# A two-layer language-model tower: copied rows by way of DRAM in the recurrent stage, H stored group by group, and later constants loaded after the gathers

**Trace summary.** How to read it: one execution, slowest core, us unless ns; L and a number is a source line. 1 busy time by engine, 2 the same in 40 slices (tenths; PEclk the granted TensorE clock), 3 DMA queues, 4 the chain that set the end, 5 groups by cost and what they waited for, 6 DMA issues and landing times. The chain is left out here.

```text
span 1345.7 us, 22868 instructions
## 1 busy us (share of the span) xinstructions
PE 1134.2 (84%) x7544; PEld 649.1 (48%) x7544; DVE 718.3 (53%) x1270; ACT 687.5 (51%) x1351; POOL 268.7 (20%) x460
## 2 busy tenths in 40 slices
PE   3789999999974999675348999999998983799992
PEld 2453333333363888531225333333336562688882
DVE  2688888888463000165467888888861137000003
ACT  3457777777831333145035777777784221333330
POOL 4232110011002344210012311111101000344431
PEclk9999999999985999888568999999999996799997
DMA  7033222222013566402213222222201012466665
GB/s 111 6 43 37 37 36 33 31 32 36 2 47 105 170 194 198 129 0 31 34 47 48 29 34 37 36 36 36 35 3 37 0 43 70 149 190 198 182 187 164
DMA packets 63411, 96.60 MB, mean 72 GB/s; under 512 B 21220, under 2 KB 41444, under 8 KB 63092
## 3 DMA queue, kind: packets, MB, share of 16 engines
q1 hardware_dynamic: 56308, 81.90, 27.8%
q0 software_dynamic: 7040, 13.90, 3.8%
HBM read 61.98 MB, written 13.04 MB: 56 GB/s over the span
## 5 line engine op out<-in xcount | busy, mean ns | idle before, releaser
L689 DVE TENSOR_REDUCE arena<-PS 128x1 f32<-128x1024 f32 x384 | 453.3, 1214 | 63.3 <-PE PS L535 63.1
L628 ACT ACTIVATE arena<-PS 128x512 f32<-128x512 f32 x768 | 420.5, 602 | 125.6 <-PE PS L548 117.4
L548 PE MATMUL PS<-arena 99*128 99x512 bf16 x768 | 261.2, 382 | 6.5 <-ACT arena L628 3.6
L535 PE MATMUL PS<-arena 96*128 96x512 bf16 x768 | 230.9, 381 | 10.6 <-DVE arena L449 8.0
L560 PE MATMUL PS<-arena 128*32 128x256 f32 x3072 | 206.2, 385 | 0.0
L1088 DVE TENSOR_TENSOR arena<-PS,arena 128x384 f32<-128x384 f32 x34 | 19.0, 558 | 306.1 <-PE PS L1027 306.1
L548 PEld LDWEIGHTS PS<-arena 99*128 99x128 bf16 x768 | 72.2, 96 | 169.1 <-ACT arena L628 93.2
L1027 PE MATMUL PS<-arena 128*128 128x192 f32 x816 | 141.6, 330 | 1.6 <-DVE arena L1088 1.6
L1027 PEld LDWEIGHTS PS<-arena 128*128 128x128 f32 x816 | 131.7, 190 | 12.8 <-issue 12.8
L560 PEld LDWEIGHTS PS<-arena 128*32 128x32 f32 x3072 | 80.4, 109 | 111.9 <-ACT arena L628 56.6
L1065 ACT ACTIVATE arena<-PS,arena 128x256 f32<-128x256 f32 x204 | 78.0, 481 | 86.9 <-PE PS L1017 86.9
(11 more groups left out here) (172 smaller groups left out, 1033.9 us busy)
## 6 DMA issues: line engine op xcount, KB each, us to landing
arena<-in_moe_w SPq DMA_DIRECT2D x68, 576.0 KB, 4.3
arena<-arena SPq DMA_DIRECT2D x96, 96.0 KB, 2.7
arena<-arena SPq DMA_DIRECT2D x96, 64.0 KB, 2.7
arena<-yrows SPq DMA_DIRECT2D x12, 384.0 KB, 5.6
arena<-in_moe_b SPq DMA_DIRECT2D x34, 96.0 KB
arena<-arena SPq DMA_DIRECT2D x96, 32.0 KB, 2.4
arena<-arena SPq DMA_DIRECT2D x192, 1.5 KB
xrows<-arena SPq DMA_DIRECT2D x2, 1536.0 KB, 6.3
```

The lines of the kernel that those rows point to most:

```text
L535: last = pe.matmul(PS[:, SQ_BANK[x % 2] + half, :], KQ[1][s][0:KA, qb * P:(qb + 1) * P], KQ[0][s][0:KA, half * 512:(half + 1) * 512], star ...
L548: pe.matmul(PS[:, bank, :], KQ[0][s][:, kb * P:(kb + 1) * P], KQ[1][s][:, half * 512:(half + 1) * 512], start=True, stop=True).then_inc(se ...
L628: act.activation(PR[:, x % 8, half * 512:(half + 1) * 512], PS[:, sk_slot(x, half)[0], :], ACT.Exp, scale=HD ** -0.5).then_inc(sem("k_take ...
L689: v.tensor_reduce(MX[:, s, qb:qb + 1], PS[:, SQ_BANK[x % 2]:SQ_BANK[x % 2] + 2, :].rearrange("p a b -> p (a b)"), AX, ALU.max)\
```

**Old kernel.**

| What | Value |
|---|---|
| Median time of the kernel | 1348.4 us |
| Time of the profiled execution | 1347.27 us |
| Span of the profiled execution | 1345.7 us |
| Mean granted clock of TensorE | 0.928 |
| Busy share: PE, DVE, ACT, POOL | 84%, 53%, 51%, 20% |
| From issue to landing, a gather of the embedding (median of 16) | 8.3 us |
| From issue to landing, a gather of the experts (median of 68) | 3.7 us |
| From issue to landing, H to DRAM in one piece of 1536 KB | 5.1 us |
| From issue to landing, a quarter of H to the output, 384 KB (median of 4) | 3.5 us |

**Reference program.**

```python
h = tok(x)                          # coords[x] @ proj_w.T, divided by its rms, times norm_w
h = h + attn0(layernorm(h))
h = h + moe0(layernorm(h))          # 8 experts, the best one
h = h + recurrent(layernorm(h))
h = h + last(h)                     # last(x) = (attention, mlp, moe)(x), residuals inside

def recurrent(x):
    xc, z = split(x @ W_in + b_in)            # 384 channels each
    xc = silu(conv(xc, 4 taps) + conv_b)
    delta = softplus(xc @ W_dt + b_dt)[..., :8]
    Bm, Cm = two blocks of 8 columns of xc @ W_x + b_x
    decay, xn = exp(-delta), xc[..., :8]
    for t in range(1024):                     # for each of the 2 sequences
        hs = hs * decay[t][None, :] + Bm[t][None, :] * xn[t][:, None]   # 8 x 8 states
        y[t] = hs @ Cm[t]
    return (pad(y) * silu(z)) @ W_out + b_out
```

**Change tried.** There are three parts. The loads of constants are split in two lists; the second one is issued only when all four groups of gathered rows are in, and a semaphore of its own is waited for in the first attention's output projection. In the recurrent stage the three tiles of RT are stored to DRAM per sequence (24 rows of 4 KB) and read back with the broadcast pattern, and SyncE does both sequences of x first, then the stores, then the spreading reads. H goes to DRAM in four groups, each when its four blocks have been added up, where it went in one piece after the stage's barrier.

```diff
@@ -258,11 +258,10 @@
 
         FIRST_LOADS = [(ident[:, :], A["ident"]), (projT[:, :], A["projT"]), (rows[:, :], A["rows"])]
         LOADS = [(c96[:, :], A["c96"]), (c128[:, :], A["c128"]),
-                 (wqkv[0][:, :, :], A["wqkv0"]), (wv[0][:, :, :], A["wv0"]), (wo[0][:, :, :], A["wo0"]),
-                 (wqkv[1][:, :, :], A["wqkv1"]), (wv[1][:, :, :], A["wv1"]), (wo[1][:, :, :], A["wo1"]),
+                 (wqkv[0][:, :, :], A["wqkv0"]), (wv[0][:, :, :], A["wv0"]), (ones[:, :], A["ones"])]
+        LATE_LOADS = [(wo[0][:, :, :], A["wo0"]), (wqkv[1][:, :, :], A["wqkv1"]), (wv[1][:, :, :], A["wv1"]), (wo[1][:, :, :], A["wo1"]),
                  (wr[0][:, :, :], A["wr0"]), (wr[1][:, :, :], A["wr1"]), (tokc[:, :], A["tokc"]), (pcol[:, :], A["pcol"]), (spare[:, :], A["spare"]),
-                 (order[:, :], A["order"]), (upper[:, :], A["upper"]), (ones[:, :], A["ones"]),
-                 (smask[:, :, :], A["smask"]), (iota[:, :], A["iota"]), (w_in[:, :, :], A["w_in"]), (w_x[:, :, :], A["w_x"]), (b_x[:, :], A["b_x"]),
+                 (order[:, :], A["order"]), (upper[:, :], A["upper"]), (smask[:, :, :], A["smask"]), (iota[:, :], A["iota"]), (w_in[:, :, :], A["w_in"]), (w_x[:, :, :], A["w_x"]), (b_x[:, :], A["b_x"]),
                  (b_z[:, :], A["b_z"]), (w_out[:, :], A["w_out"]), (ssum[:, :, :], A["ssum"])]
 
 
@@ -272,9 +271,16 @@
                 sp.dma_start(dst, src).then_inc(sem("first_consts"), 16)
             for dst, src in LOADS:
                 sp.dma_start(dst, src).then_inc(sem("consts"), 16)
+            for g in range(NG):
+                sp.wait_ge(sem(f"gathered{g}"), 64)
+            for dst, src in LATE_LOADS:
+                sp.dma_start(dst, src).then_inc(sem("late_consts"), 16)
 
         def first_loaded(eng):
             eng.wait_ge(sem("first_consts"), 16 * len(FIRST_LOADS))
+
+        def late_loaded(eng):
+            eng.wait_ge(sem("late_consts"), 16 * len(LATE_LOADS))
 
         def consts_loaded(eng):
             eng.wait_ge(sem("consts"), 16 * len(LOADS))
@@ -750,6 +756,7 @@
 
 
         def wo_pe(pe, l):
+            late_loaded(pe)
             pe.wait_ge(sem("norm_done"), NH)
             for j in range(4, NG * DC):
                 turn_cx(pe, j)
@@ -766,12 +773,14 @@
             act.activation(spent[:, n:n + 1], epsc[:, 0:1], ACT.Sqrt)
 
         def wo_act(act, l):
+            late_loaded(act)
             for j in range(4, NG * DC):
                 copy_cx(act, l, j)
             if l == 0:
                 fetch_root(act, 2)
 
         def wo_dve(v, l):
+            late_loaded(v)
             v.wait_ge(sem("bo_added"), 1)
             for b in range(NB):
                 v.wait_ge(sem("wo_projected"), b + 1)
@@ -907,6 +916,7 @@
 
         def router_sp(sp, l):
             if l == 1:
+                sp.wait_ge(sem("h_kept"), 16 * NG)
                 sp.dma_start(HK[:, :, :].rearrange("p b d -> p (b d)"), H_KEPT).then_inc(sem("h_back"), 16)
             sp.wait_ge(sem("ln_scaled"), NB)
             sp.dma_start(by_block(XROWS[l]), XT[:, :, :]).then_inc(sem("rows_stored"), 16)
@@ -1181,7 +1191,9 @@
                 .then_inc(sem(name), 1)
 
 
+        H_KEPT = dram("h_kept", [P, NB * D], F32)
         XROW = dram("x_rows", [B, NS, S], F32)
+        DBC = dram("dbc_rows", [B, 3, NS, S], F32)
 
         def strip(g):
             return slice(VW * g, VW * (g + 1))
@@ -1253,10 +1265,17 @@
                 sp.dma_start(XROW[b], XS[0:NS, 0, b * S:(b + 1) * S]).then_inc(sem("x_stored"), 16)
                 sp.wait_ge(sem("x_stored"), 16 * (b + 1))
                 sp.dma_start(REP[3][b * 64:(b + 1) * 64, :], XROW[b].unsqueeze(0).broadcast_to([NS, NS, S])).then_inc(sem("inputs_loaded"), 16)
+            for b in range(B):
                 sp.wait_ge(sem("dbc_evac"), 2 * (b + 1))
+                for q in range(3):
+                    sp.dma_start(DBC[b, q], RT[32 * q:32 * q + NS, b * S:(b + 1) * S]).then_inc(sem(f"dbc_stored{b}"), 16)
+            for b in range(B):
+                sp.wait_ge(sem(f"dbc_stored{b}"), 16 * 3)
                 for q, name in enumerate(("decay_loaded", "inputs_loaded", "c_loaded")):
-                    sp.dma_start(REP[q][b * 64:(b + 1) * 64, :],
-                                 RT[32 * q:32 * q + NS, b * S:(b + 1) * S].unsqueeze(1).broadcast_to([NS, NS, S])).then_inc(sem(name), 16)
+                    sp.dma_start(REP[q][b * 64:(b + 1) * 64, :], DBC[b, q].unsqueeze(1).broadcast_to([NS, NS, S])).then_inc(sem(name), 16)
+            for g in range(NG):
+                sp.wait_ge(sem("mamba_added"), 4 * (g + 1))
+                sp.dma_start(H_KEPT[:, 4 * g * D:4 * (g + 1) * D], H[:, 4 * g:4 * g + 4, :].rearrange("p b d -> p (b d)")).then_inc(sem("h_kept"), 16)
 
         def conv_w(j, ch):
             return c128[:, C128["conv_w"] + 3 * j + ch:C128["conv_w"] + 3 * j + ch + 1]
@@ -1322,12 +1341,6 @@
                     eng.drain()
 
 
-        H_KEPT = dram("h_kept", [P, NB * D], F32)
-
-        def keep_sp(sp):
-            sp.dma_start(H_KEPT, H[:, :, :].rearrange("p b d -> p (b d)")).then_inc(sem("h_kept"), 16)
-            sp.wait_ge(sem("h_kept"), 16)
-
         def norm_dve(v):
             c = Chain(v, sem("norm_in_place"))
             v.wait_ge(sem("blocks_seen"), NB * BEFORE["again"])
@@ -1336,7 +1349,7 @@
             last.then_inc(sem("norm_var"), 1)
             v.wait_ge(sem("norm_root"), 1)
             c(v.reciprocal(RI[:, :], RS[:, :]))
-            v.wait_ge(sem("h_kept"), 16)
+            v.wait_ge(sem("h_kept"), 16 * NG)
             for b in range(NB):
                 v.tensor_scalar(H[:, b, :], H[:, b, :], MV[:, b, 0:1], RI[:, b:b + 1], ALU.subtract, ALU.mult)\
                  .then_inc(sem("H_normed"), 1)
@@ -1393,7 +1406,7 @@
             *experts(0, "moe0"),
             *clear(2), ln(2),
             dict(pe=mamba_pe, act=mamba_act, sp=mamba_sp, dve=mamba_dve, pool=lambda e: add_row(e, "b_out", "b_out_added", "ln_scaled", NB)),
-            *clear(3), dict(sp=keep_sp, dve=norm_dve, act=norm_act), *attention(1, 3, "ln1_g", "ln1_b"),
+            *clear(3), dict(dve=norm_dve, act=norm_act), *attention(1, 3, "ln1_g", "ln1_b"),
 
             *clear(4), dict(pe=turn_pe, act=turn_act),
             dict(pe=mlp_pe, act=mlp_act, dve=mlp_dve,
```

**Outcome.** Faster: a run takes 1.5% less time than it did.

The kernel after the change takes 1327.76 us (median of 4 runs, 1326.45 to 1332.22) against 1347.81 us before (4 runs). The ratio is 0.9854 with a 95% interval of 0.9837 to 0.9870, which is 17.5 to 22.0 us. The profiled execution has a span of 1324.6 us at a mean granted clock of 0.935, where the one before had 1345.7 us at 0.928.

The account below looks back on a forecast made before the run. The prediction took the kernel as a whole to be bound by TensorE, with the change acting where it waits for transfers; 14.5, 2.5 and 6 us sum to 23 us, giving 1325 us, between 1317 and 1333 us.

Parts of the forecast that it names:

- the reason given for the embedding: Embedding: last gather, issued at 22.12, has its group turned only at 32.75; faster gathers would turn it near 26.5.
- the visible sign: Recurrent stage: second read of x issued at 641.39, channel ready near 622, its store behind three spreads issued from 624.25.
- The recurrent term, 14.5 us: Recurrent stage: product of B and x starts near 641 instead of 654.10, and the wait for C goes: 14.5 us off.
- the step that let the reads start as soon as the stores were issued: Recurrent stage: RT rows ready about 627.2, stores issued by 628.9, fifth read lands about 10 us plus 1.5 us later.
- 13 us and 1.3 us: Recurrent stage: 13 us off the wait before the product, plus the 1.3 us wait for C behind the scan.
- The normalisation, 2.5 us: Normalisation's 3.20 us wait for H's copy: last quarter issued about 1 us earlier, landing in 3.5 not 5.1: 2.5 off.
- The embedding, 6 us: Embedding: without constants in the queues, the last group is turned near 26.5 instead of 32.75: 6 us off.
- the 3.7 us borrowed from the experts' gathers: Embedding: a gather without constants in the queues should land in about 3.7 us, as those of the experts do.
- The way to the other side: Recurrent stage and first attention: six DRAM reads at 4.9 us, late constants delaying copies: 1352 us; slower given 0.02.

**Why the prediction was right, and where its terms were off.**

The prediction was 1325 us, in a range of 1317 to 1333 us, as a sum of 23 us: 14.5 in the recurrent stage, 2.5 in the normalisation, 6 in the embedding. The kernel took 1327.76 us. The direction, the three places and their order of size were right; each of the three terms was off, by 0.7 to 2.6 us, and the reason given for the embedding did not hold.

**The main cause.** Most of the gain comes from the recurrent stage, where decay, B and C are spread from 8 rows to 64 partitions. Straight from SBUF that ran at 54 GB/s, 4.9 us for 256 KB; by way of DRAM it runs at 124 GB/s, 2.1 us. VectorE's wait for its inputs fell from 26.89 to 16.27 us, and a wait of 1.3 us for C behind the scan went. What made the old spread slow was the place of its rows. Two kernels, one run each, kept the old order and the direct spreads but read rows of another tile, so that decay, B and C are left out. With eight partitions four apart as the source, the rate was 115 to 129 GB/s, the wait 14.69 us and the kernel took 1333.75 us; with eight neighbouring partitions of the same tile it was 49 GB/s, 28.71 us and 1348.84 us. The Trainium skill, page "SBUF — State Buffer", section on the DMA port swizzle, states that four neighbouring partitions share one port to DMA and that a port moves about 27.2 GB/s. Eight neighbouring partitions lie on two ports by that rule, and the estimate from it is 54 GB/s; the traces agree with 49 to 54. What then holds both the spread from rows four apart and the read from DRAM near 124 GB/s was not tested.

**The order of the transfers** was named in the prediction as the visible sign (x of the second sequence read back at 641.39 us though it was ready near 622) and put in one sum with the rate. Alone it is the smaller part: with only x's round trips moved ahead, the wait fell by 3.2 us to 23.69, C's wait went too, and the kernel took 1344.02 us against 1348.16. With DRAM but the old order the wait fell by 6.3 us to 20.60, C's wait went, and the kernel took 1340.34 us.

**The recurrent term, 14.5 us, was measured at 11.9.** The rate of a read was right (2 to 2.4 us estimated, 2.1 measured), and so were half of the engines (share 0.51). What failed is the step that let the reads start as soon as the stores were issued, 1.7 us after the last evacuation. The first read was issued 3.0 us after it (624.14 against 621.12). SyncE waited 2.0 us there for the stores of the first sequence to land; they were issued behind x's second read (issued at 617.98), and the windows of the trace have 41 KB moved from 618 to 621 us and 418 KB in the 3 us behind that. From the first issue to the product it took 13.25 us where 11.5 were put down as 10 us for five reads and 1.5 us of latency: five reads at 2.1 us are 10.6, which leaves about 2.7 us for the latency. The sum itself is loose too, as its parts, 13 us and 1.3 us, give 14.3.

**The normalisation, 2.5 us, was measured at 3.2.** The mis-sized number is the landing of the last quarter of H: 3.5 us was taken from the output's stores, and 2.3 us was measured (median of the four quarters), so that the copy ended before the reciprocal did. With H stored in groups alone the wait of 3.2 us was gone as well, and the kernel took 1344.29 us against 1348.16.

**The embedding, 6 us, was measured at 3.7.** The step that failed is that the last gather decides when the last group is turned, at 32.75 us before and 26.5 after. It did not even before the change: there the second and third group waited for gathers (0.41 and 0.94 us), and the fourth was turned with no idle time ahead of it, behind the work on the third. After the change only the first group waits for its rows, and TensorE's own chain of transposes, evacuation and projection takes 4.7 to 6.0 us for each group behind it, so the last was turned at 29.01, when all gathers had landed since 27.05 (the first of the late constants, which wait for them, is issued there). The gathers count only by the first group, where this chain starts: its last gather is issued at 7.17 and the group is turned at 12.36. With the 3.7 us borrowed from the experts' gathers, and not the 5.2 us measured, the chain would have started 1.5 us earlier and, by an estimate, turned the last group near 27.5. With the constants' split alone the last group was turned at 29.28 and the kernel took 1345.12 us against 1348.16.

**What made up for it.** The three waits give 11.9 + 3.2 + 3.7 = 18.8 us, 4.2 us short of the 23. The span of the profiled execution fell by 21.1 us; the rest, 2.4 us, lies between the first normalisation and the recurrent stage, where the change adds nothing but the loads of the late constants and a wait for them. 1.4 us of it are in the second normalisation, whose transposes ran at a granted clock of 0.84 in this window of 4 us (first line) where the kernel before had 0.50, the lower of its two levels, 1.2 GHz (second line). In both TensorE had been idle for 3.83 us before them:

```profile
386.20:390.20 4.00, 3.57 (x27) 3.33 (x25) 2.58 (x9) 3.49 (x8) 0.00 (x0) 0.84 0.09 29
...
389.60:393.60 4.00, 4.00 (x21) 4.00 (x20) 2.63 (x10) 2.72 (x6) 0.00 (x0) 0.50 0.08 26
```

Nothing shows it to be an effect of the change. From the first output projection to the router, five more kernels have the old code up to that point: two, with only the order changed and with only H's copies changed, needed 20.6 and 20.7 us, the other three 22.0 us like the kernel before, and so did the one with only the constants changed. What the last 1.0 us is was not settled, but the six kernels without the late constants start the recurrent stage's last evacuation at 625.1 to 628.6 us in their traces, so 2.4 us is within what one trace differs from the next. It was luck that this difference went the prediction's way. The runs' difference, 20.05 us with an interval of 17.5 to 22.0, holds 18.8 as well as 21.1.

**The way to the other side**, that reads from DRAM would spread no faster than those from SBUF (1352 us, in which the delay of the attention had no term of its own), did not happen. Nor did late constants delay the attention: the last is issued at 35.40 us, and the attention's first own copies go out at 60.78.

**What to carry to other kernels.**

When a DMA replicates a few rows of SBUF, look at GB/s beside the DMA share: 54 GB/s at the same share of busy engines at which another transfer moves 124 says that a busy engine is waiting, here for the source. Rows laid four partitions apart, or a detour by DRAM (here 3.0 us from the last evacuation to the first read), more than doubled the rate. In a queue issued in order, send small round trips ahead of large transfers and start the wait for a store as late as possible. When a wait is removed, ask what ends it next before crediting all of it: here the gathers gave way to TensorE's own chain after 3.7 of the 6 us. And look for the wait in the row that is to move: the last group's row had none even before.

**What the runs showed of the hardware that was not expected.**

- Eight partitions of one tile, read with the same shapes, repeats and bytes, give 49 GB/s when they are neighbours and 115 to 129 GB/s when they are four apart.
- A slow transfer holds up the engine that issues: the six direct spreads took SyncE 19.07 us to issue in a row (the longest 4.9 us), the six reads from DRAM 3.69 us.
- Both kinds of spread keep the DMA share near one half (0.46 and 0.51), and a read from DRAM onto 64 partitions stays at 124 GB/s. The Trainium skill, page "DMA: Bandwidth & Descriptors", section on why a DMA increments its semaphore by 16, states that a transfer is split over the largest number of engines, at most 16, that divides the slowest dimension of both sides. The source's slowest dimension is 8 here, so it is 8 engines by that rule; the shares agree. A pattern with more engines was not tried.
- Gathers of rows of 256 bytes keep the DMA engines busy while they move little. These windows of the kernel after lie between the early and the late constants, with hardly anything but gathers in flight:

```profile
12.00:16.00 4.00, 1.62 (x6) 1.13 (x7) 0.00 (x0) 1.87 (x2) 2.93 (x4) 1.00 0.90 26
16.00:20.00 4.00, 3.33 (x12) 2.36 (x10) 1.43 (x4) 2.52 (x9) 3.08 (x4) 1.00 0.90 26
```

The engines are busy for 0.90 of the time and move 26 GB/s.
